# Attention stage: a unit's softmax sums read one step earlier, its products with V begun at step 4, six buffers of probabilities

## What was changed

`SUM_AT` and `DIV_AT` fall by one step. The products of keys step 0 of a unit are issued in step 4 and no longer in step 5; for `kp` from 0 to 6 `late` is 4, 4, 3, 3, 2, 2, 2 instead of 5, 5, 4, 4, 3, 3, 2. So steps 2 and 3 of a unit have no product, where steps 2, 3 and 4 had none; steps 5 and 6 have two, where 6, 7 and 8 had two; all others have one. `probs` has six buffers instead of seven, and the wait on them is adapted.

```diff
-SUM_AT, DIV_AT = 2, 3
+SUM_AT, DIV_AT = 1, 2
...
-        return max(2, (10 - kp + 1) // 2 if kp < 6 else 0)
+        return max(2, (9 - kp) // 2 if kp < 4 else 0)
...
-        probs = [sb("probs%d" % i, [128, 1024], BF16) for i in range(7)]
+        probs = [sb("probs%d" % i, [128, 1024], BF16) for i in range(6)]
...
-                               probs[s % 7][:, k * 512:k * 512 + 512], kc == 0, kc == 31)
+                               probs[s % 6][:, k * 512:k * 512 + 512], kc == 0, kc == 31)
...
-                            wait_pos(act, s_av, s - 6)
-                        act.activation(probs[s % 7][:, k * WE:k * WE + WE], R[(s * WE2 + k) % NE][:],
+                            wait_pos(act, s_av, s - 5)
+                        act.activation(probs[s % 6][:, k * WE:k * WE + WE], R[(s * WE2 + k) % NE][:],
                                        AF.Exp).then_inc(s_exp, 1)
```

## The program it belongs to

```python
scores = jnp.einsum('bhqd,bhkd->bhqk', q, k)
attn = jax.nn.softmax(scores, axis=-1) / jnp.asarray(HEAD_DIM ** 0.5, x.dtype)
out = jnp.einsum('bhsl,bhlv->bhsv', attn, v)
out = jnp.transpose(out, (0, 2, 1, 3)).reshape(b, n, H * E)
return out @ Wo_w.T + Wo_b
```

## Baseline

| what | value |
|---|---|
| median of 3 runs | 2706.52 us (2705.67 to 2707.32) |
| the profiled execution: its time, and its span | 2710.51 us, 2708.8 us |
| TensorE busy over the span | 2441.6 us (90%) |
| VectorE, ScalarE, GpSimd busy | 43%, 30%, 20% |
| attention, 800 to 900 us: TensorE, VectorE, ScalarE busy | 92.60, 88.89, 76.68 of 100 us |
| granted TensorE clock there, and over the span | 1.00, 0.965 |

### One profiled run, no edit

How to read it: one execution, slowest core, us unless ns; L and a number is a source line. 1 busy time by engine, 2 the same in 40 slices (tenths; PEclk the granted TensorE clock), 3 DMA queues, 4 the chain that set the end, 5 groups by cost and what they waited for, 6 DMA issues and landing times. The chain is left out here.

```text
span 2708.8 us, 36130 instructions; the slowest of 8 cores (2691.9 to 2708.8 us)
## 1 busy us (share of the span) xinstructions
PE 2441.6 (90%) x11664; PEld 1107.0 (41%) x11664; DVE 1154.7 (43%) x1498; ACT 815.9 (30%) x1380; POOL 534.8 (20%) x471
## 2 busy tenths in 40 slices
PE   4999899997999999999978887579999989999996
PEld 2344344442444444444424444234444434444443
DVE  1101200008888888888858776011121221121123
ACT  0001000003777777777754555000000200000002
POOL 1332243335222222222223545100000000000000
PEclk9999999997999999999989898789999999999998
DMA  8966787745355554555556775872222579322247
GB/s 265 268 155 164 216 242 218 212 130 123 109 152 162 159 157 147 159 157 149 165 172 237 250 260 205 283 252 86 78 70 76 157 266 308 118 70 78 70 155 264
DMA packets 176950, 471.64 MB, mean 174 GB/s; under 512 B 15618, under 2 KB 23938, under 8 KB 163586
## 3 DMA queue, kind: packets, MB, share of 16 engines
q1 hardware_dynamic: 170580, 424.77, 52.0%
q10 hardware_dynamic: 6192, 44.57, 4.3%
HBM read 359.70 MB, written 101.19 MB: 170 GB/s over the span
## 5 line engine op out<-in xcount | busy, mean ns | idle before, releaser
L29 PE MATMUL pf<-wbf,x2T 128*128 128x512 bf16 x4096 | 920.1, 382 | 57.0 <-DMA wbf<-wbb_d 44.6
L487 DVE TENSOR_REDUCE racc<-sS 128x1 f32<-128x1024 f32 x512 | 611.8, 1222 | 69.8 <-PE sS L29 59.8
L29 PEld LDWEIGHTS pf<-wbf,x2T 128*128 128x128 bf16 x4096 | 401.6, 98 | 554.8 <-issue 84.0
L531 ACT ACTIVATE probs<-rb 128x512 bf16<-128x512 f32 x1024 | 547.4, 598 | 166.7 <-PE rb L29 165.8
L966 DVE TENSOR_TENSOR r<-pf,r 128x512 bf16<-128x512 f32 x128 | 86.1, 672 | 757.9 <-PE pf L29 757.7
L29 PE MATMUL pp<-OT,w_bf 128*128 128x512 bf16 x1536 | 359.2, 387 | 46.3 <-DVE w_bf L199 39.5
L29 PE MATMUL rb<-qe,kTa 128*128 128x512 bf16 x1024 | 321.4, 380 | 46.5 <-ACT probs L531 45.1
L29 PE MATMUL sS<-kTa,qm 128*128 128x512 bf16 x1024 | 312.9, 388 | 21.5 <-DVE racc L487 13.9
L29 PE MATMUL a<-probs,V 128*128 128x512 bf16 x1024 | 289.9, 380 | 0.2 <-ACT probs L531 0.2
L139 POOL CAST OT<-xstg 128x2048 bf16<-128x2048 f32 x96 | 181.7, 1893 | 409.7 <-PE pp L29 243.9
L386 POOL CAST wb<-wf 128x512 bf16<-128x512 f32 x256 | 156.7, 613 | 513.3 <-DMA wf<-wbT 512.5
(11 more groups left out here) (67 smaller groups left out, 1136.5 us busy)
## 6 DMA issues: line engine op xcount, KB each, us to landing
xstg<-xrot SPq DMA_DIRECT2D x96, 1024.0 KB, 7.5
wbf<-wbb_d SPq DMA_DIRECT2D x160, 512.0 KB, 3.8
wf<-wbT SPq DMA_DIRECT2D x256, 256.0 KB, 3.3
wbb_d<-wb SPq DMA_DIRECT2D x128, 256.0 KB, 3.5
xt<-xrow SPq DMA_DIRECT2D x16, 2048.0 KB, 9.4
out<-ost ACTq DMA_DIRECT2D x32, 1024.0 KB, 11.3
x2r_d<-xr SPq DMA_DIRECT2D x16, 1024.0 KB, 11.8
x2T_d<-x2t SPq DMA_DIRECT2D x16, 1024.0 KB, 13.5
```

The lines of the kernel that those rows point to most:

```text
L29: return pe.matmul(o, l, r, start=st, stop=sp, skip_group_check=True)
L487: dve.reduce_max(racc[:, (q % 2) * 8 + c:(q % 2) * 8 + c + 1], S[i % 2][:], AX.X, negate=True).then_inc(s_sr, 1)
L531: act.activation(probs[s % 7][:, k * WE:k * WE + WE], R[(s * WE2 + k) % NE][:], AF.Exp).then_inc(s_exp, 1)
```

## Expected

TensorE was taken to set the pace in the attention, standing 1.42 us per unit for ScalarE's exponentials. Saving 31 x 0.42 = 13 us gave 2706.5 - 13 = 2693.5 us, range 2686 to 2702.

## Measured

Run time stayed within half a per cent, down by 0.49%.

The changed kernel takes 2694.62 us (median of 5 runs), the kernel before 2706.52 us. The ratio is 0.9951, 95% interval 0.9935 to 0.9966: faster by 0.5%. The medians differ by 11.9 us; the ratio's interval is 9 to 18 us. The ratios, and the times given with the experiments, leave out runs in which one die of the chip was granted a lower TensorE clock; in the fourth experiment five of six runs were of that kind, so its time is that of the one left and its trace is read on the die that kept its clock.

A forecast was written before the change was run, and what follows sets the result against it.

The forecast's parts named there:

- The size per unit: In the attention, TensorE's wait for exponentials shrinks once per unit from 1.42 to about 1.0 us, by a product's 0.42 us.
- The work itself stays the same, so 31 x 0.42 us is saved: Over the attention's 31 units, TensorE's work is unchanged and the shorter waits save 13 us, from 2706.5 to 2693.5 us.
- VectorE's part: VectorE, busy 89 of 100 us there, gets fewer two-product steps to catch up in; may eat some gain, no size given.
- Slack of the divide, and buffers: Divide's end (888.56) and first product (889.42) both come a step earlier, slack remains; six buffers suffice, products at most four steps late.
- The rival, that ScalarE stands for the old unit's last product: Sums wait for a product behind `sS`, held up to 0.6 us; costs 0.18 us per unit, about 2712 us; chance 0.06.
- The sum over the stage: Over the attention stage, 0.42 us saved in each of 31 units, 13 us in all.

The follow-up runs named there:

- the fourth experiment: Kernel before with products from keys step 6 on lagging three steps instead of two, sums, divide and seven buffers as before; one run, 2697.76 us.

## Afterwards

### Why the prediction was right

The prediction was 2693.5 us, 13 us faster; measured were 2694.62 us and a ratio of 0.9951 (0.9935 to 0.9966).

**The main cause.** In the attention TensorE sets the pace. Once per unit (one head and 512 queries, 16 steps) ScalarE leaves the exponentials of the scores for 1.3 us to take the sums' logarithm and exponential (the detour). TensorE works on until its three score buffers are full, and stands. The detour follows the exponentials of one step. Before, TensorE had no product of exponentials with V in that step, came to the full buffers early and stood for 1.42 us; now it has the old unit's last product there, comes later and stands for 1.18 us. Behind the detour lie two steps without a product, as before (then 3 and 4, now 2 and 3), so nothing is returned. A unit takes 23.30 instead of 23.72 us, and from the first to the last exponential the stage takes 739.8 instead of 754.9 us.

**The size per unit was right, its place only in part.** The prediction let a product's 0.42 us fall into the shadow of the detour, so that the one wait of 1.42 us would shrink to 1.0 us. It shrank by 0.24 us. The product does not run under the detour: it ended at 881.09 and the detour began at 881.27, since the sums read what it writes. It sets back by 0.43 us what stands behind it in TensorE's list. The rest of the gain came from a smaller gap ahead of the wait: before, the two matmuls of scores (`rb`) of the step behind the sums' step took 0.79 us instead of 0.59 us,

```profile
884.95 0.79 PE L29 MATMUL rb<-qe,kTa 128*128 128x512 bf16 x2
```

since the second had to wait until an exponential of the sums' step gave a buffer back; with a product ahead of them they take 0.59 us,

```profile
880.93 0.59 PE L29 MATMUL rb<-qe,kTa 128*128 128x512 bf16 x2
```

and that gap of 0.20 us is gone. Together that is 0.24 + 0.20 = 0.44 us, and the unit shows 0.42 us. A product of a step was priced at 0.42 us from the distance of two matmuls; the trace has pairs every 0.43 us, at a granted clock of 1.00 (2.4 GHz). The Trainium skill, "TensorE: Matmul & The Clock Gate", section "Wait — 56ns, not 53.3ns?", states 215.7 ns from start to start for 512 columns at that clock; the 0.43 us for two agree.

**"The work itself stays the same, so 31 x 0.42 us is saved" left out a condition.** That sum credited the move of the sums alone. With sums and divide one step earlier and the products as before the ratio was 1.0003 (0.9991 to 1.0014) and a unit took 23.73 us: the large wait fell to 1.18 us just the same, but three steps without a product were left behind the detour, and small gaps of 0.45 us gave the gain back. In such a step TensorE is done after 0.86 us (two pairs of matmuls), while ScalarE's exponentials of a step take 1.08 us and a reduction on VectorE 1.2 us; with a product TensorE takes 1.30 us. With the products earlier and the sums as before the ratio was 1.0021 (1.0003 to 1.0038): the step of the sums still had no product, the wait stayed at 1.43 us, and the first product also waited for the divide. Of these two moves, neither gains without the other. The prediction was for both and came out right, but its reason would have given a gain of 13 us to the first alone; that nothing took the gain back is luck as far as its reasoning goes.

**VectorE's part was seen the wrong way round.** The prediction feared that fewer steps with two products, in which VectorE catches up, would eat some of the gain. TensorE's wait for the maxima was 10.1 us before and 10.3 us after. With sums and divide moved alone, two of the three gaps (0.11 and 0.22 us) lay ahead of the scores (`sS`) whose maxima VectorE finds, where VectorE was still working, and those followed three steps without a product; it is such steps in a row that press on VectorE, and the change leaves no more of them behind the detour than there were.

**Slack of the divide, and buffers: right.** The divide ends 0.95 us ahead of the first product, 0.86 us before. With seven buffers instead of six the changed kernel had a ratio of 0.9958 (0.9943 to 0.9974) and a stage of 739.3 us, the same.

**The rival, that ScalarE stands for the old unit's last product, did not come true.** ScalarE reads the sums 0.03 us after its exponentials, as before; in two units of the trace it stood for 0.27 us, 0.5 us in all.

**The step's number is not what counts.** With the sums left behind step 2 and the products lagging three steps, so that the last one falls into that step and two steps without one follow, a unit also took 23.30 us and the wait 1.18 us. There neither the sums nor the unit's first product come earlier than before.

**The sum over the stage was a little short.** On the profiled core the stage gained 15.1 us, not 13: 30 intervals between sums gave 712.47 - 700.34 = 12.13 us (from 671.64 to 1384.11 before, 670.81 to 1371.15 after). The other 3.0 us lie ahead of the first sums (2.1 us) and behind those of the last unit but one (0.9 us); no experiment took these apart. In the profiled executions the span gained 2.4 us less than the stage, since the stage began 1.2 us later and what lies behind it took 1.2 us longer; the change touches neither. The interval of the kernel's gain, 9 to 18 us, holds both 13 and 15 us.

### What to carry to other kernels

When a helper engine in a pipeline must make a detour, put it behind a step in which the engine that sets the pace has much work that need not wait for the helper (here the product, whose exponentials were already done). What is behind the blocked instruction in that engine's list can't fill the gap: with the products alone begun a step earlier the wait stayed at 1.43 us. Then look at what the move leaves behind: a stretch in which the pacing engine has less work than its consumers need time for returns the gain in gaps of 0.1 to 0.2 us, which the list of waits hardly shows (37.9 us for exponentials where the kernel was no faster, 39.1 us where it was) and which are found by laying the start times of one period beside those of the other kernel. A delay that repeats once per period is best priced by that period (23.72 against 23.30 us), which is far sharper than the kernel's time.

### What the runs showed that was not expected

The wait that the trace names need not be the one that held: with the products moved alone, most waits of the first product (3.0 us in 14 times) are put down to exponentials that had long been done, while in all 31 units the start came 0.25 to 0.30 us after the divide's end.

The Trainium skill, "Perfetto Trace Analysis", section "Optimization Strategy", says that the same gap repeating on the engine that should be saturated can mean too few buffers. Here such a gap repeats once per unit, and it begins when three score buffers are full; but a seventh buffer of probabilities left the stage at 739.3 against 739.8 us, and a product put in ahead of the gap shortened it. Whether a fourth score buffer would, no run here shows.
